# Scan layers: the norm's product on ScalarE and GpSimd instead of VectorE

### What does this kernel compute?

```python
def rmsnorm(x, w):
    return x * lax.rsqrt(jnp.mean(x * x, axis=-1, keepdims=True) + EPS) * w

def mamba_layer(x, p):
    in_w, cw, cb, xp_w, dtw, dtb, a_log, dp, ow, nw = p
    h = rmsnorm(x, nw)
    xz = jnp.einsum('blh,ch->blc', h, in_w)
    u, z = jnp.split(xz, 2, axis=-1)
    u = jax.nn.silu(causal_conv(u, cw, cb))
    proj = jnp.einsum('bli,ci->blc', u, xp_w)
    dt_r, Bm, Cm = (proj[..., :R], proj[..., R:R + N], proj[..., R + N:])
    dt = jax.nn.softplus(jnp.einsum('blr,ir->bli', dt_r, dtw) + dtb)
    A = -jnp.exp(a_log)
    y = selective_scan(u, dt, A, Bm, Cm, dp)   # h = exp(dt*A)*h + (dt*u)*B ; y = sum_n h*C + u*D
    y = y * jax.nn.silu(z)
    return x + jnp.einsum('bli,hi->blh', y, ow)
```

### Which lines change?

VectorE still corrects rstd, now into the tile RSTD in SBUF instead of PSUM. The product of residual and weight goes to ScalarE (two instructions, scale = weight, written to HT, after `act_rstd`), the product with rstd to GpSimd (two instructions, in place in HT). GpSimd's third dt step, which belongs to the half-step before, is cut in two: `pool_log1p` comes ahead of these products, `pool_step` behind the product with C of unit 2 (`times_c(j, 2)`). The wait for the loaded weight moves to ScalarE with its product.

```diff
--- before.py
+++ after.py
@@ -368,6 +368,7 @@
 
 
 
+
         def act_square(act, s, g, j, entering=False):
             if not entering:
                 act.wait_ge(s["x_added"], KC * (j + 1))
@@ -401,15 +402,21 @@
                                            ).then_inc(s["newton_half"], 1)
             dve.wait_ge(s["newton_half"], j + 1)
             dve.wait_ge(s["rstd_scaled"], j + 1)
-            nc.vector.scalar_tensor_tensor(out=R[0][0:KP, :], in0=R[1][0:KP, :], scalar=-3.0 * DIM, in1=RSTD,
+            nc.vector.scalar_tensor_tensor(out=RSTD, in0=R[1][0:KP, :], scalar=-3.0 * DIM, in1=RSTD,
                                            op0=ALU.add, op1=ALU.mult).then_inc(s["rstd_exact"], 1)
-            dve.wait_ge(s["rstd_exact"], j + 1)
+
+        def act_weighed(act, s, g, j):
             if g == 0 and j > 0:
-                dve.wait_ge(s["in_next"], 16 * (j // 2 + 1))
+                act.wait_ge(s["in_next"], 16 * (j // 2 + 1))
             for k in range(KC):
-                nc.vector.scalar_tensor_tensor(
-                    out=HT[:, k, :], in0=X[:, k, half[g]], scalar=norm_w[:, k:k + 1], in1=R[0][0:KP, :],
-                    op0=ALU.mult, op1=ALU.mult).then_inc(s["h_ready"], 1)
+                nc.scalar.activation(HT[:, k, :], X[:, k, half[g]], ACT.Identity, scale=norm_w[:, k:k + 1]
+                                     ).then_inc(s["x_weighed"], 1)
+
+        def pool_norm(pool, s, j):
+            pool.wait_ge(s["rstd_exact"], j + 1)
+            for k in range(KC):
+                pool.wait_ge(s["x_weighed"], KC * j + k + 1)
+                nc.gpsimd.tensor_tensor(HT[:, k, :], HT[:, k, :], RSTD, ALU.mult).then_inc(s["h_ready"], 1)
 
 
 
@@ -550,12 +557,19 @@
                                  ).then_inc(s["log_ready"], 1)
 
         def pool_dt(pool, s, g, j, m, entering=False):
+            pool_log1p(pool, s, j, m)
+            pool_step(pool, s, g, j, m, entering)
+
+        def pool_log1p(pool, s, j, m):
             turn = IT * j + m + 1
             pool.wait_ge(s["kept_ready"], turn)
             nc.gpsimd.tensor_tensor(E3[:, :], E3[:, :], E1[:, m, :], ALU.add).then_inc(s["lost_done"], 1)
             pool.wait_ge(s["lost_done"], turn)
             pool.wait_ge(s["log_ready"], turn)
             nc.gpsimd.tensor_tensor(E3[:, :], E2[:, :], E3[:, :], ALU.add).then_inc(s["log1p_done"], 1)
+
+        def pool_step(pool, s, g, j, m, entering=False):
+            turn = IT * j + m + 1
             pool.wait_ge(s["log1p_done"], turn)
             pool.wait_ge(s["dt_relu"], turn)
             nc.gpsimd.tensor_tensor(DT[:, m, half[g]], DT[:, m, half[g]], E3[:, :], ALU.add
@@ -578,7 +592,7 @@
                                     ).then_inc(s["a_negated"], 1)
 
         names = ("a_loaded a_exp a_negated skipped gated out_part out_in x_added squared ss_in rstd_log rstd_done "
-                 "rstd_squared rstd_scaled newton_half rstd_exact h_ready proj_in xi_ready conv_in u_sum u_ready "
+                 "rstd_squared rstd_scaled newton_half rstd_exact x_weighed h_ready proj_in xi_ready conv_in u_sum u_ready "
                  "g_ready xp_in dtr_ready bc_copied bc_stored b_in0 b_in1 b_in2 b_in3 c_in0 c_in1 c_in2 c_in3 dt_in "
                  "dt_abs dt_relu dt_exp one_plus dt_log kept_ready log_ready lost_done log1p_done dt_parts dtu_ready "
                  "dt_marked dtup_ready da_ready dbu_done scan_done hc_first hc_done y_in out_next in_next early_next dt_next "
@@ -621,6 +635,7 @@
                 act_a(act, s, 0)
                 act_square(act, s, 0, 0, True)
                 act_rstd(act, s, 0)
+                act_weighed(act, s, 0, 0)
                 act_projected(act, s, 0, 0, 0, 0, True)
                 act_projected(act, s, 0, 0, 1, 1)
                 act_convolved(act, s, 0, 0, 0, 0)
@@ -639,6 +654,7 @@
             @block.gpsimd
             def _(pool):
                 pool_a(pool, s, 0, 1)
+                pool_norm(pool, s, 0)
                 for m in range(IT):
                     pool_dt(pool, s, 0, 0, m, True)
 
@@ -790,6 +806,7 @@
                 act_square(act, s, g, j)
                 decays(j, 4)
                 act_rstd(act, s, j)
+                act_weighed(act, s, g, j)
                 spread_dtu(j, 1)
                 decays(j, 5)
                 act_projected(act, s, g, j, 0, 0)
@@ -844,8 +861,11 @@
                 times_c(j, 0)
                 times_c(j, 1)
                 if j > 0:
-                    pool_dt(pool, s, i, j - 1, IT - 1)
+                    pool_log1p(pool, s, j - 1, IT - 1)
+                pool_norm(pool, s, j)
                 times_c(j, 2)
+                if j > 0:
+                    pool_step(pool, s, i, j - 1, IT - 1)
                 times_c(j, 3)
                 if i == 0:
                     pool_a(pool, s, (j // 2 + 1) % 2, j // 2 + 1)
```

### What did one profiled run look like?

One profiled execution on the slowest core, in us unless ns is written; L12 is line 12 of the kernel. 1 busy time (PEld: TensorE's weight loads), 2 busy tenths in 40 slices (PEclk: granted clock), 3 DMA queues, 4 the chain that ended last, 5 costly groups with the idle time before them and its releaser, 6 DMA issues. The chain is left out here.

```text
span 4918.1 us, 39469 instructions
## 1 busy us (share of the span) xinstructions
PE 3874.1 (79%) x12103; PEld 1889.3 (38%) x12103; DVE 3607.4 (73%) x2551; ACT 2642.9 (54%) x4809; POOL 2565.3 (52%) x1265
## 2 busy tenths in 40 slices
PE   1589889898898998988989989686788612499795
PEld 1133333333333333333333333245644501269552
DVE  0099999999999999999999999461251389622264
ACT  0367667667666676676666766452312157412252
POOL 4178888878878888888788887302100011011000
PEclk9899999999999999999999999897877555599896
DMA  2222322323223123223232232104502000129300
GB/s 46 74 103 89 135 85 102 124 83 128 98 92 145 72 99 138 79 112 118 82 141 85 96 130 83 51 1 146 152 1 58 10 0 0 30 69 260 86 1 10
DMA packets 94974, 419.44 MB, mean 85 GB/s; under 512 B 18811, under 2 KB 39732, under 8 KB 58508
## 3 DMA queue, kind: packets, MB, share of 16 engines
q1 hardware_dynamic: 86292, 402.00, 23.7%
q0 software_dynamic: 5792, 8.30, 0.6%
q10 hardware_dynamic: 2680, 6.62, 0.5%
HBM read 400.87 MB, written 16.01 MB: 85 GB/s over the span
## 5 line engine op out<-in xcount | busy, mean ns | idle before, releaser
L832 POOL TENSOR_TENSOR H<-H,CR 128x2048 f32<-128x2048 f32 x352 | 1591.6, 4529 | 352.7 <-DVE H L892 352.4
L892 DVE TENSOR_TENSOR_SCAN H<-DA,DB 128x2048 f32<-128x2048 f32 x384 | 1696.7, 4419 | 80.9 <-PE Y L715 72.7
L715 PE MATMUL Y<-H,ident 128*128 128x512 f32 x3072 | 1453.0, 625 | 101.6 <-POOL H L832 101.6
L767 ACT ACTIVATE DA<-DT,A 128x512 f32<-128x512 f32 x1536 | 974.6, 710 | 146.3 <-DVE H L892 145.1
L715 PEld LDWEIGHTS Y<-H,ident 128*128 128x128 f32 x3072 | 609.0, 202 | 944.2 <-issue 780.6
L879 DVE TENSOR_TENSOR DB<-DTUP,BR 128x2048 f32<-128x2048 f32 x384 | 882.3, 2298 | 82.5 <-ACT DTUP L775 61.2
L419 PE MATMUL R<-FO,WIN 96*128 96x512 f32 x792 | 369.8, 603 | 37.6 <-ACT G L467 32.6
L436 PE MATMUL R<-U,DG 128*128 128x508 f32 (+3 forms) x792 | 356.7, 593 | 6.2 <-ACT U L427 6.2
L419 PEld LDWEIGHTS R<-FO,WIN 96*128 96x128 f32 x792 | 149.3, 192 | 243.4 <-issue 177.7
L436 PEld LDWEIGHTS R<-U,DG 128*128 128x128 f32 x792 | 148.4, 190 | 203.6 <-issue 174.1
L343 POOL TENSOR_TENSOR DTU<-DTU,G 128x512 f32<-128x512 f32 x97 | 122.8, 1266 | 146.3 <-DVE DTU L336 146.3
(11 more groups left out here) (495 smaller groups left out, 5545.4 us busy)
## 6 DMA issues: line engine op xcount, KB each, us to landing
BR<-bc_rows SPq DMA_DIRECT2D x130, 1024.0 KB, 6.9
CR<-bc_rows SPq DMA_DIRECT2D x130, 1024.0 KB, 6.3
WU<-s_up SPq DMA_DIRECT2D x25, 1152.0 KB, 8.4
WD<-s_down SPq DMA_DIRECT2D x25, 576.0 KB, 5.1
WD<-a_w SPq DMA_DIRECT2D x23, 579.0 KB, 4.2
WU<-a_w SPq DMA_DIRECT2D x23, 576.0 KB, 5.1
DG<-m_diag SPq DMA_DIRECT2D x17, 768.0 KB, 4.4
WIN<-m_in SPq DMA_DIRECT2D x17, 576.8 KB, 4.7
```

The lines of the kernel that those rows point to most:

```text
L715: ins = nc.tensor.matmul(Y[:, :], c["ident"][:, :], H[:, v % RING, r, :], start=(n == 0), stop=(n == STATE - 1))
L767: nc.scalar.activation(DA[:, v % RING, r, :], DT[:, m, half[j % 2]], ACT.Exp, scale=A[:, t % 2, at:at + 1]).then_inc(s["da_ready"], 1)
L832: nc.gpsimd.tensor_tensor(H[:, v % RING, :, :], H[:, v % RING, :, :], CR[:, q, :, :], ALU.mult).then_inc(s["hc_done"], 1)
L892: nc.vector.tensor_tensor_scan(H[:, v % RING, :, :].rearrange("p r t -> p (r t)"), DA[:, v % RING, :, :].rearrange("p r t -> p (r t)"), DB ...
```

### How fast was the old version?

| | |
|---|---|
| time, median of 3 runs | 4938.24 us (4936.97 to 4942.73) |
| profiled execution, own time / span | 4919.78 us / 4918.1 us |
| PE busy | 3874.1 us (79%) |
| DVE busy | 3607.4 us (73%) |
| ACT busy | 2642.9 us (54%) |
| POOL busy | 2565.3 us (52%) |
| scans, L892 DVE | x384, 1696.7 us, 4419 ns each |
| DB, L879 DVE | x384, 882.3 us, 2298 ns each |
| H times C, L832 POOL | x352, 1591.6 us, 4529 ns each |
| sum of states, L715 PE | x3072, 1453.0 us, 625 ns each |

### Did it help?

The kernel needs nearly the same time, 0.43% less.

The changed kernel takes 4917.37 us (median of 22 runs, 4909.04 to 4942.06), the kernel before 4937.8 us beside it (22 runs, 4926.48 to 4959.59). The ratio is 0.9957, with a 95% interval from 0.9943 to 0.9971: 21 us faster.

The account below looks back on a forecast made before the run. In the scan layers, VectorE's work plus its waits for TensorE's chain set the time; ending TensorE's stall for U saves 0.8 us a half-step, 26 us in all, giving 4912 us, range 4899 to 4929.

Parts of the forecast that it names:

- VectorE's 45 us: Norm's two products, 1.40 us, leave VectorE's stream in each of 32 half-steps; worth only what TensorE's chain gains.
- VectorE's 69.0 us of waiting for Y at scan 7: VectorE waits for TensorE's sum Y, 1.18 us in the half-step shown, 69.0 us over some 30 half-steps.
- The stall: TensorE's first convolution waits 1.05 us for U, ordinarily 0.24; DB 1.4 us earlier saves 0.8 us a half-step, 26 us.
- the wait at scan 7: VectorE's wait for TensorE's Y: the other 0.6 us lengthens it from 1.2 to about 1.8 us.
- GpSimd's products: Two norm products at 1.27 us end near 1521.6, TensorE asks at 1522.09: slack about 0.45 us.
- The rival on the slow side: GpSimd's products with hand-overs take 2 us longer, projection starts 1.5 us late: 4960 us; chance of slower 0.06.
- The price of that: GpSimd's product with C for scan 3 starts some 1.7 us later; TensorE reads it long after.

### Why was the prediction right, and where its sum was off?

The prediction was 4912 us, 26 us less, with 0.81 for faster by over 0.2%; measured were 4917.37 us against 4937.8 us, 21 us less. Direction and cause were right, and the time lies in the range.

**The main cause.** The change gains because TensorE's chain no longer waits for ScalarE's copy of the first projected tile to U. The kernel before with only that copy moved ahead of ScalarE's DTUP copy and of the decays of unit 5, and with all the norm's products still on VectorE, needed 2833.1 us from its first scan to its last; the changed kernel needs 2833.6 us, the kernel before 2856.5 us. That is the whole gain, without moving the norm at all; timed, that kernel took 0.9967 (0.9950 to 0.9983) of the time of the kernel before.

**That VectorE's 45 us would not be the gain.** The prediction said that work taken off VectorE ahead of scan 7 is given back there, except for what TensorE gains. Starts of the scans, summed over the whole stretch, show it (us):

| from scan to scan | before | after |
|---|---|---|
| 0 to 2 | 490.4 | 489.4 |
| 2 to 3 (the norm) | 304.1 | 255.3 |
| 3 to 7 | 926.0 | 956.0 |
| 7 to 11 | 889.5 | 889.8 |
| 11 to the next 0 | 246.5 | 243.0 |

Of 48.8 us gained between scans 2 and 3, 30 us are lost again by scan 7. Two further VectorE instructions of 1.30 us together, put behind scan 5, cost nothing (2832.1 us); the same two put ahead of the residual, where TensorE's chain begins, cost 81 us (2914.5 us). The prediction laid VectorE's 69.0 us of waiting for Y at scan 7; they stand at two places, over the scan layers 39.2 us at scan 7 and 34.0 us at scan 0. Only the first kind grew with the change, to 66.6 us.

**The term that was mis-sized.** The stall was put at 0.8 us a half-step, 26 us in all, from the idle time of the weight load: 1.05 less the usual 0.24 us. The chain from the end of the residual to scan 7 measures 40.56 us before and 40.07 us after, so it is 0.49 us a half-step, 15.7 us in all. Residual, projection and convolution in the kernel before, then in the changed one:

```profile
1509.76 1.25 DVE L366 TENSOR_TENSOR XT<-XT,R 96x512 f32<-96x512 f32 x2
...
1522.52 3.60 PE L419 MATMUL R<-FO,WIN 96*128 96x512 f32 x8
1526.33 3.68 PE L436 MATMUL R<-U,DG 128*128 128x512 f32 x8 [0.22 <-ACT U L427]
```

```profile
1501.57 1.25 DVE L366 TENSOR_TENSOR XT<-XT,R 96x512 f32<-96x512 f32 x2
...
1514.32 3.60 PE L426 MATMUL R<-FO,WIN 96*128 96x512 f32 x8
1517.76 3.58 PE L443 MATMUL R<-U,DG 128*128 128x512 f32 x8
```

In these traces a weight load starts ahead of its matmul, for the projection at 1522.09 against 1522.52 us, so part of its lateness was lead that was used up and not time lost by the matmuls. TensorE's own row for that convolution had only 0.22 us of idle. From the projection's start to the convolution's it is 3.81 us before and 3.44 us after, 0.37 us of the 0.49; another 0.10 us went by within the convolution (3.52 and 3.42 us from its start to the next sum of states). For the same reason the wait at scan 7 grew to 2.10 us, not to 1.8 us.

**What the sum left out.** The other 7.2 us of the 22.9 us come with TensorE's clock, at which the prediction put nothing: 3.5 us less between scan 11 and the next scan 0, 3.0 us less in chains longer than the usual 40.56 us, the rest in small parts. So it is partly luck that the forecast gain of 26 us came near the measured one: the stall was sized 10 us too high, and 7 us of gain that the sum didn't have made up for most of it. Both kernels let TensorE wait 2.8 us for GpSimd ahead of the sum of unit 9:

```profile
1581.72 3.70 PE L715 MATMUL Y<-H,ident 128*128 128x512 f32 x8 [2.77 <-POOL H L832]
```

```profile
1573.06 12.26 PE L731 MATMUL Y<-H,ident 128*128 128x512 f32 x24 [2.78 <-POOL H L849]
```

In the kernel before the granted clock (the share of its full clock that TensorE got) behind that wait differs between half-steps, though the wait doesn't; here are two of them (stretch, length, busy time of PE, PEld, DVE, ACT, POOL, granted clock, DMA share, GB/s):

```profile
1580.00:1585.00 5.00, 3.28 (x8) 1.44 (x8) 4.87 (x2) 5.00 (x10) 5.00 (x2) 1.00 0.50 175
1670.00:1675.00 5.00, 4.67 (x6) 2.09 (x7) 4.71 (x2) 5.00 (x9) 5.00 (x3) 0.50 0.75 313
1675.00:1680.00 5.00, 5.00 (x11) 2.06 (x11) 2.78 (x1) 4.23 (x7) 4.42 (x2) 0.85 1.01 416
```

At 1.00 (2.4 GHz) scan 0 came 6.89 us behind scan 11, at 0.50 (1.2 GHz) 9.24 us, and the next chain was then 41.15 us instead of 40.56 us. Seven of 31 half-steps were of the slow kind. In the changed kernel none was; from the second half-step on the same place has a middle value each time, as in these two:

```profile
1571.80:1576.80 5.00, 3.74 (x5) 1.65 (x6) 4.87 (x2) 5.00 (x10) 5.00 (x2) 0.66 0.57 200
1660.00:1665.00 5.00, 3.19 (x4) 1.45 (x5) 4.87 (x2) 5.00 (x10) 5.00 (x2) 0.69 0.46 156
```

There scan 0 comes 7.80 to 7.90 us behind scan 11. From the fifth on the half-steps are 88.74 to 88.78 us long (the first four 87.20, 90.81, 88.93 and 89.25 us), where those before ran from 88.25 to 90.98 us all along. The Trainium skill, TensorE: Matmul & The Clock Gate, What's actually happening, says that the clock follows how busy the engine has been recently; the traces agree in that the lower values stand behind waits, though behind the same wait of 2.77 us the clock was 1.00 in one half-step and 0.50 in the next. The kernel before with only the copy moved has the even half-steps too, 88.74 to 88.99 us, so they come with the shorter chain and not with the moved norm. Why the clock behind that wait became the same every time once the chain was 0.49 us shorter wasn't isolated, and with one profile of each kernel it isn't shown how far the 7.2 us vary.

**GpSimd's part of the path.** The prediction had GpSimd's products ready 0.45 us ahead of TensorE; the trace has 0.53 us. This rests on the cut of the third dt step: with that step whole ahead of the products, the projection waited up to 1.1 us for them and the kernel took 1.0035 times the time of the kernel before (1.0017 to 1.0053). The rival on the slow side, that the products come late, was thus real, and what keeps it away is 2.7 us of dt work moved behind the product with C. The price of that was as forecast: the next product with C starts 1.6 us later against the residual (17.77 instead of 16.17 us), and ends 4.6 us before TensorE reads it.

### What carries over to other kernels?

- Where the busiest engine waits for another at one place in each round, what is taken off it ahead of that place is only worth what the other engine's chain gets shorter; follow that chain for the one wait that the change touches, and ask whether a change of order alone removes it.
- Size a stall of TensorE from the starts of its matmuls, not from the weight loads' idle time, of which a part is lead.
- Work given to a third engine must be ready when its reader asks: here 0.53 us of slack were made by splitting that engine's other work, and without the split the gain turned into a loss.

### What did the runs show of the hardware?

Of two VectorE instructions of 32x512 elements behind scan 5, both inputs in SBUF, the first took 0.69 us in every half-step and the second 5.00 to 5.01 us, while GpSimd worked; with one input in PSUM both took 0.686 to 0.694 us every time, and there too GpSimd was at work. The pair beside GpSimd's product with C, with both inputs in SBUF:

```profile
1577.91 5.61 DVE L599 SCALAR_TENSOR_TENSOR FO<-ones 32x512 f32<-32x512 f32 x2
1577.96 5.01 POOL L857 TENSOR_TENSOR H<-H,CR 128x2048 f32<-128x2048 f32 x1 [1.00 <-DVE H L920]
```

With one input in PSUM, the summary of all 64 and the product with C beside the pair at 1528.68 us:

```profile
L598 DVE SCALAR_TENSOR_TENSOR FO<-BR,DTUP x64: 686/690/694, 286.0 to 3038.0; 32x512 f32<-32x512 f32 x64
...
1528.73 4.54 POOL L856 TENSOR_TENSOR H<-H,CR 128x2048 f32<-128x2048 f32 x1 [1.00 <-DVE H L919]
```

With both inputs in SBUF GpSimd's product, 4.53 us as a rule, took 5.01 us. VectorE's second instruction began 0.57 us behind it and ended 0.55 us behind its end, so it seems to have waited for the whole product. The Trainium skill, SBUF — State Buffer, Who interferes with whom, says that a VectorE instruction with two SBUF inputs contends with a GpSimd instruction that reads SBUF, and one with at most one SBUF input, outside VectorE's 2-port modes, doesn't; both halves agree with these runs.

The second surprise is the price of work at the head of TensorE's chain: 1.30 us more there lengthened the half-step by 2.5 us on average (81 us over 32), 0.8 us of it in the chain to scan 7. In half of the half-steps TensorE's wait ahead of the squares' sum was 4.75 us instead of 3.29 us, and the 5 us behind it had a granted clock of 0.50 instead of 0.66.
